# Attention over sorted edges: the first 384 destinations summed densely from the count strips, the rest by sparse groups

### Which function is being tuned?

```python
dst = jnp.minimum((3125 * jax.random.uniform(key, (50000,)) ** 2.0).astype(jnp.int32), 99999)
_o = jnp.argsort(dst, stable=True)
src, dst = src[_o], dst[_o]

def _L0_gnn_ref(h, W, attn, edge_src, edge_dst):        # h = layernorm(x)
    a_src, a_dst = attn[0][:64], attn[0][64:]
    for hd in range(4):
        z = h @ W[hd].T
        e = leaky_relu((z @ a_src)[edge_src] + (z @ a_dst)[edge_dst], 0.01)
        m = segment_max(e, edge_dst)
        ex = jnp.exp(e - m[edge_dst])
        den = segment_sum(ex, edge_dst)
        alpha = ex / jnp.maximum(den[edge_dst], 1e-09)
        outs.append(segment_sum(alpha[:, None] * z[edge_src], edge_dst))
    return jnp.concatenate(outs, axis=1)
```

### Which lines change?

The range stage also computes the first group that holds an edge to a destination of 384 or more, and the edge loop starts there. The windows of the earlier groups leave the loop. The first three tiles of destinations are summed densely instead: for each of the 25 source tiles, ScalarE loads a strip of `adj` and the tile's rows, makes the two exponentials of both slopes for 384 destinations and four heads, VectorE takes their maximum and multiplies by the counts, and TensorE adds twelve matmuls into two banks. Two source tiles go into each of the first 13 groups. Indices now come through a small buffer, since the start is dynamic; the matmuls that only signalled are dropped; and the one-hot buffers come free by a signal of TensorE in place of ScalarE's.

```diff
+                do(e.tensor_scalar(word_w, wl[0:1, ROWS:2 * ROWS], float(DENSE), 1000.0, ALU.is_lt, ALU.mult))
+                do(e.tensor_tensor(word_w, word_w, K.count[0:1, 0:ROWS], ALU.add))
+                do(e.tensor_reduce(from_c[:, 0:1], word_w, AX, ALU.min))
+                do(e.tensor_scalar(K.first_g[:, 0:1], from_c[:, 0:1], float(4 * (GROUPS - DENSE_TURNS - 2)), None, ALU.min))
+                do(e.tensor_scalar(K.first_g[:, 0:1], K.first_g[:, 0:1], 2, None, ALU.arith_shift_right))
...
+                do(e.tensor_scalar(before_w, before_w, from_c[:, 1:2], 0.0, ALU.subtract, ALU.max))
...
-WORD = (32, 1024)
+GROUPS = NCH // 4
+DENSE = 3
+DENSE_TURNS = (T + 1) // 2
...
+        def groups(e, first_g, body, left_over):
+            body(0, "first", False)
+            with e.Fori(1, DENSE_TURNS) as r:
+                body(r, "both", False)
+            left_over()
+            with e.Fori(DENSE_TURNS, last_turn(e)) as r:
+                body(some(r), None, False)
+            body(some(last_turn(e)), None, True)
...
             def _(e):                                                  # SyncE
                 e.dma_start(x[:], tiles_of(K.xres[0:NP, :])).then_inc(x_in, 16)
+                def load_index(r, k):
+                    e.dma_start(index[:, k, :], column(K.src_i, r, first_g, k)).then_inc(index_in[k], 16)
...
+                        e.wait_ge(gathered[k], 16 * CH * (r + 1))
+                        load_index(r + 1, k)
+                        e.wait_ge(summed, c + 1)
+                        load_rows(r + 1, k)
...
+                        e.wait_ge(index_in[k], 16 * (r + 1))           # GpSimd
+                        if late(c, 4):
+                            e.wait_ge(msg_made, c)
+                        for i in range(CH):
+                            e.indirect_dma_start(got[:, k, i, :], None, K.feat, bass.IndirectOffsetOnAxis(ap=index[:, k, i:i + 1], axis=0)).then_inc(gathered[k], 16)
...
-                    e.matmul(lk[k % 2][0:EP, 0:2], zero[:, 0:EP], zero[:, 0:2], start=False, stop=True, skip_group_check=True).then_inc(looked, 1)
...
-                    e.matmul(scratch[:, 0:2], zero[:, 0:P], zero[:, 0:2], start=True, stop=True).then_inc(chunk_done, 1)
+                def dense_sums(t, i, n):                               # TensorE
+                    e.wait_ge(dense_w[i], n)
...
+                    for w in range(DENSE):
+                        for h in range(HEADS):
+                            at = (w * 2 + h % 2) * HF
+                            ins = e.matmul(dn[h // 2][:, at:at + HF], high_e[:, i, h, w * P:(w + 1) * P], z_sb[:, i, h, :], start=False, stop=last, skip_group_check=True)
+                    ins.then_inc(dense_used[i], 1)
...
+                        if dense == "both" and k == 1:
+                            dense_sums(0 if isinstance(r, int) and r == 1 else 2 * r - 2, 1, r)
+                        if dense == "both" and k == 3:
+                            dense_sums(2 * r - 1, 0, r)
...
+                def dense_load(t, i, n):                               # ScalarE
+                    if late(n, 1):
+                        e.wait_ge(dense_used[i], n)
+                    e.dma_start(block_sb[:, i, :], K.adj[bass.ds(t * P, P), 0:DN]).then_inc(block_in[i], 16)
+                    e.dma_start(z_sb[:, i, :, 0:HD], K.feat[bass.ds(t * P, P), 0:D].rearrange("p (h f) -> p h f", h=HEADS)).then_inc(block_in[i], 16)
+                def dense_exps(t, i, heads):
+                    for h in heads:
+                        e.activation(high_e[:, i, h, :], shift[:, 0, h, :], ACT.Exp, bias=K.a_src[:, h, bass.ds(t, 1)])
+                        ins = e.activation(low_e[:, i, h, :], shift[:, 1, h, :], ACT.Exp, bias=a_low[:, h, bass.ds(t, 1)])
+                    ins.then_inc(dense_exp[i], 1)
...
+                        if dense == "both" and k < 2:
+                            if k == 0:
+                                dense_load(2 * r - 1, 0, r - 1)
+                            dense_exps(2 * r - 1, 0, (2 * k, 2 * k + 1))
+                        if dense and k >= 2:
+                            if k == 2:
+                                dense_load(2 * r, 1, r)
+                            dense_exps(2 * r, 1, (2 * k - 4, 2 * k - 3))
...
+                def dense_weights(i, n):                               # VectorE
+                    e.wait_ge(dense_exp[i], 2 * n)
+                    e.tensor_tensor(high_e[:, i, :, :], high_e[:, i, :, :], low_e[:, i, :, :], ALU.max).then_inc(dense_max[i], 1)
+                    e.wait_ge(block_in[i], 32 * n)
+                    e.scalar_tensor_tensor(out=high_e[:, i, :, :], in0=high_e[:, i, :, :], scalar=BIG, in1=block_sb[:, i:i + 1, :].broadcast_to([P, HEADS, DN]),
+                                           op0=ALU.min, op1=ALU.mult).then_inc(dense_w[i], 1)
...
-                            e.wait_ge(evicted, p + 1 + 3 * again)
+                            e.wait_ge(hot_used, p + 1 + 3 * again)
...
+                        if dense == "both" and k == 0:
+                            dense_weights(1, r)
+                        if dense == "both" and k == 2:
+                            dense_weights(0, r)
+                groups(e, first_g, body, lambda: dense_weights(1, DENSE_TURNS))
                 e.wait_ge(all_in, 1)
+                for i in range(2):
+                    sums = dn[i][:, 0:2 * DENSE * HF].rearrange("p (w h f) -> p w h f", h=2, f=HF)
+                    link(e.tensor_copy(acc[:, 0:DENSE, 2 * i * HD:2 * (i + 1) * HD].rearrange("p w (h f) -> p w h f", h=2), sums[:, :, :, 0:HD]))
+                    link(e.tensor_copy(acc[:, 0:DENSE, D + 2 * i:D + 2 * i + 2], sums[:, :, :, HD]))
```

More of the change, by code:

```diff
@@ L486, in edge_ranges @@
         line = ph.sb("line", [1, 4, ROWS])
+        from_c = ph.sb("from_c", [1, 2])
         lo_i = ph.sb("lo_i", [EP, ETILES], I32)
@@ L596, in _ @@
                 do(e.tensor_tensor(before_w, before_w, many_w, ALU.subtract))
+                do(e.tensor_scalar(word_w, wl[0:1, ROWS:2 * ROWS], float(DENSE), 1000.0, ALU.is_lt, ALU.mult))
[3 more added lines that the diff above has]
+                do(e.tensor_scalar(K.first_g[:, 0:1], K.first_g[:, 0:1], 2, None, ALU.arith_shift_right))
+                do(e.tensor_copy(from_c[:, 0:1], K.first_g[:, 0:1]))
+                do(e.tensor_scalar(K.first_g[:, 1:2], from_c[:, 0:1], -1.0, float(GROUPS - 1), ALU.mult, ALU.add))
+                do(e.tensor_scalar(from_c[:, 0:1], from_c[:, 0:1], 4.0, None, ALU.mult))
+                do(e.tensor_scalar(word_w, K.count[0:1, 0:ROWS], from_c[:, 0:1], None, ALU.is_lt))
+                do(e.tensor_tensor(word_w, word_w, many_w, ALU.mult))
+                do(e.tensor_reduce(from_c[:, 1:2], word_w, AX, ALU.add))
+                do(e.tensor_scalar(before_w, before_w, from_c[:, 1:2], 0.0, ALU.subtract, ALU.max))
                 do(e.scalar_tensor_tensor(out=word_w, in0=many_w, scalar=32.0, in1=first_w, op0=ALU.mult, op1=ALU.add))
@@ L1225, in edge_attention @@
     BF16, FP16 = mybir.dt.bfloat16, mybir.dt.float16
-    GROUPS = NCH // 4
     V = 2 * HEADS
+    DN = DENSE * P
+    HF = HD + 1
     with Phase(nc, "att") as ph:
@@ L1235, in edge_attention @@
         table = ph.sb("table", [P, T, V, 3], BF16)
-        zero = ph.sb("zero", [P, P], BF16)
+        zero = ph.sb("zero", [P, 512], BF16)
         rows = ph.sb("rows", [P, 4, EC], FP16)
+        index = ph.sb("index", [EP, 4, CH], I32)
         got = ph.sb("got", [EP, 4, CH, FW])
@@ L1243, in edge_attention @@
         sa, sb_, sm = (ph.sb(n, [EP, 4, CH, HEADS]) for n in ("sa", "sb", "sm"))
+        shift = ph.sb("shift", [P, 2, HEADS, DN])
+        a_low = ph.sb("a_low", [P, HEADS, T])
+        high_e, low_e = ph.sb("high_e", [P, 2, HEADS, DN]), ph.sb("low_e", [P, 2, HEADS, DN])
+        block_sb = ph.sb("block", [P, 2, DN])
+        z_sb = ph.sb("z", [P, 2, HEADS, HF])
         lk = [ph.ps(f"lk{i}") for i in range(2)]
         ag = [ph.ps(f"ag{k}") for k in range(4)]
-        scratch = ph.ps("scratch")
+        dn = [ph.ps(f"dn{i}") for i in range(2)]
         numbered, tabled, zeroed, x_in, stored, tick, passed = (ph.sem(n) for n in ("numbered", "tabled", "zeroed", "x_in", "stored", "tick", "passed"))
         row_in = [ph.sem(f"row_in{k}") for k in range(4)]
+        index_in = [ph.sem(f"index_in{k}") for k in range(4)]
         gathered = [ph.sem(f"gathered{k}") for k in range(4)]
[L1250 to L1253, removed]
+        hotT_made, hotT_used, summed, scored, exp_made, msg_made = (
+            ph.sem(n) for n in ("hotT_made", "hotT_used", "summed", "scored", "exp_made", "msg_made"))
+        hot_made, hot_used, agged, evicted, all_in, step, closing, x_made = (
+            ph.sem(n) for n in ("hot_made", "hot_used", "agged", "evicted", "all_in", "step", "closing", "x_made"))
+        spread, shifted, lowered, ones_made, dense_in = (ph.sem(n) for n in ("spread", "shifted", "lowered", "ones_made", "dense_in"))
```

(185 more changed lines are left out.)

4 lines of the change are left out of this document (2 added, 2 removed).

### Where does the old version spend its time?

One profiled execution on the slowest core, in us unless ns is written; L12 is line 12 of the kernel. 1 busy time (PEld: TensorE's weight loads), 2 busy tenths in 40 slices (PEclk: granted clock), 3 DMA queues, 4 the chain that ended last, 5 costly groups with the idle time before them and its releaser, 6 DMA issues. The chain is left out here.

```text
span 4193.0 us, 62838 instructions
## 1 busy us (share of the span) xinstructions
PE 2996.3 (71%) x15734; PEld 2381.9 (57%) x15735; DVE 2071.6 (49%) x4435; ACT 1006.2 (24%) x2382; POOL 1063.4 (25%) x831
## 2 busy tenths in 40 slices
PE   3466555527777774995699779996874895895795
PEld 2233333325555554893255569995874784695785
DVE  6799999964444445345633341113337223534322
ACT  1033344410111111231122113332431222241121
POOL 0000000048888860331000013331000563000363
PEclk9898788756778885998899779998985998996898
DMA  2422343344444434662455536663872774594576
GB/s 72 173 94 99 127 143 133 126 125 102 100 100 100 99 76 184 200 181 76 167 176 181 211 118 183 181 180 96 308 254 84 181 189 124 207 313 173 136 187 191
DMA packets 366752, 644.74 MB, mean 154 GB/s; under 512 B 58284, under 2 KB 292208, under 8 KB 349008
## 3 DMA queue, kind: packets, MB, share of 16 engines
q1 hardware_dynamic: 277008, 538.10, 37.6%
q0 software_dynamic: 89600, 104.92, 12.8%
HBM read 478.29 MB, written 167.39 MB: 154 GB/s over the span
## 5 line engine op out<-in xcount | busy, mean ns | idle before, releaser
L2043 POOL DMA_INDIRECT blk_xg<-xn,gidx x200 | 196.0, 980 | 1465.8 <-POOLq L67 1276.7
L1308 POOL DMA_INDIRECT att_got<-feat,edges_src_i x400 | 528.2, 1320 | 133.7 <-issue 114.5
L2079 PE MATMUL blk_h<-blk_xT,blk_w 128*128 128x128 f32 x4608 | 556.8, 278 | 0.0
L2079 PEld LDWEIGHTS blk_h<-blk_xT,blk_w 128*128 128x128 f32 x4608 | 539.6, 195 | 0.5
L2121 ACT ACTIVATE blk_hidT<-blk_h,blk_w 128x128 f32<-128x128 f32 x1152 | 328.4, 368 | 870.5 <-PE blk_h L2079 870.5
L2089 PE MATMUL blk_y<-ffn_w,blk_hidT 128*128 x2304 | 530.2, 379 | 0.0
L755 PE MATMUL cnt_acc<-cnt_hot_cell,cnt_hot_src 125*128 x1216 | 292.6, 396 | 259.5 <-DVE cnt_hot_cell L862 257.8
L2054 POOL DMA_INDIRECT xres<-blk_y,sidx x200 | 316.9, 1584 | 586.5 <-DVE blk_y L2157 400.7
L1336 PE MATMUL att_ag<-att_msg,att_hot 125*128 125x260 f32 x992 | 339.6, 501 | 159.0 <-DVE att_hot L1443 151.3
L2089 PEld LDWEIGHTS blk_y<-ffn_w,blk_hidT 128*128 128x128 f32 x2304 | 422.6, 190 | 49.9 <-issue 0.7
L2154 DVE TENSOR_TENSOR blk_y<-blk_y,ffn_b 128x256 f32<-128x256 f32 x200 | 85.0, 425 | 723.7 <-PE blk_y L2089 718.3
(11 more groups left out here) (352 smaller groups left out, 3935.4 us busy)
## 6 DMA issues: line engine op xcount, KB each, us to landing
blk_w<-in_L_w1b SPq DMA_DIRECT2D x88, 1028.0 KB
blk_w<-in_L_w1b SPq DMA_DIRECT2D x112, 514.0 KB
agg_block<-adj SPq DMA_DIRECT2D x50, 832.0 KB, 4.4
adj<-cnt_strip SPq DMA_DIRECT2D x25, 1600.0 KB, 7.1
adjT<-cnt_counts SPq DMA_DIRECT2D x25, 1600.0 KB, 10.5
agg_block<-adj SPq DMA_DIRECT2D x50, 768.0 KB, 4.1
agg_block<-adjT SPq DMA_DIRECT2D x25, 832.0 KB, 4.2
agg_feat<-feat SPq DMA_DIRECT2D x150, 128.0 KB, 4.4
```

The source lines that it names most:

```text
L1308: e.indirect_dma_start(got[:, k, i, :], None, K.feat, bass.IndirectOffsetOnAxis(ap=K.src_i[:, t:t + 1], axis=0)).then_inc(gathered[k], 16)
L2043: e.indirect_dma_start(xg[:, b % B4, :], None, K.xn, bass.IndirectOffsetOnAxis(ap=K.gidx[:, b:b + 1], axis=0)).then_inc(gathered[b % B4], 16)
L2079: ins = e.matmul(h_ps[s][c // 4][:, (c % 4) * 128:(c % 4 + 1) * 128], w1[:, s4, h * F + c * 128:h * F + (c + 1) * 128], xT[:, s, h, :], st ...
```

### What were the times without the change?

| what | value |
|---|---|
| time, median of 3 | 4194.92 us |
| profiled execution: time, span | 4194.74 us, 4193.0 us |
| TensorE, VectorE, ScalarE, GpSimd busy | 71%, 49%, 24%, 25% of the span |
| gathers of the attention stage, first and last start | 896.2 to 1556.6 us |
| gathers: count, busy, idle before | 400, 528.2 us, 133.7 us |
| one-hot sums on TensorE, records, busy | 992, 339.6 us |

### What happened to the run time?

Faster: a run takes 2.7% less time than it did.

The kernel with the change takes 4081.28 us (median of four, 4076.95 to 4084.30), the one before 4193.57 us in the same session: a ratio of 0.973 (95% interval 0.9713 to 0.9747), 112 us gained. The forecast was 4045 us in a range of 3995 to 4110. The profiled execution took 4084.30 us, with a span of 4082.6 us.

A forecast was written before the change was run, and what follows sets the result against it. GpSimd was taken to pace edge attention at 6.6 us a chunk; about 50 chunks at 7.8 and 18 at 6.6 make 509 us for 660, less 13 us: net gain near 140 us, 4045 us, range 3995 to 4110.

The forecast's parts named there:

- Fewer chunks on GpSimd: Edge attention loop: 32 chunks leave at 6.6 us each, taking 211 us off GpSimd, the pacing engine.
- TensorE takes over with the dense matmuls: Dense chunks of the edge loop: TensorE needs 7.5 to 8 us, beyond GpSimd's 6.6; about 50 chunks at 7.8 us.
- start and end: Attention stage: index loads queued behind the x load delay the first gather; range words and closing copies add; about 13 us.
- The better case: Edge attention stage: with TensorE's clock kept high, eight records in 2.31 us, the gain is up to 195 us.
- half a dense tile: TensorE per dense chunk: 2.4 us, from 4.8 us a tile for 12 float matmuls of two records, held by weight loads.
- a hand-over: Dense chunk: about a microsecond from VectorE to TensorE, added to TensorE's time.
- the forecast's floor: GpSimd in the edge loop: a chunk of four gathers takes 6.6 us whatever the other engines do.
- way to slower: Dense chunks: in-order waits from ScalarE through VectorE to TensorE add up, 11 us a chunk, 4210 us; slower overall given 0.05.

### Why was the prediction right, and where its steps failed?

**What it forecast.** Fewer chunks on GpSimd, which set the pace, saves 211 us; about 50 chunks then run at 7.8 us because TensorE takes over with the dense matmuls; start and end cost 13 us. These terms make 138 us, 4057 us; the forecast was put 12 us lower, at 4045, without a term for it. The better case that it named, 195 us gained with TensorE's clock kept high, did not come: the granted clock was 0.83 over chunks 36 to 82 in both kernels. Measured: 4081 us, 112 us gained, inside the range.

**The main cause of the gain is the 32 chunks that left, and it was read correctly.** The pacing engine before was GpSimd: four gathers of 1.33 us with 0.30 us between make 6.5 us a chunk. The 32 chunks took 205 us in the trace of before, and with the dense work left out entirely, but the loop begun at the same later group, the kernel took 3986 us, 209 us below the 4195 of before. (Its first message comes 14 us later than before, and 18 us are won in the loop and behind it, so the agreement with 205 is partly chance.) The dense work gives 95 us of that back, some 10 us of which lie in later stages that the cut doesn't touch.

**Start and end.** 13 us were forecast for the longer word chain, the index loads behind the load of x, and the closing copies. The trace has 6.3 us until the stage opens, uncertain by some 5 us from one execution to the next, and 6.0 us more until the first message: 12 us, though nearly nothing at the close.

**The step that failed: that TensorE sets the pace of the dense chunks.** The forecast added TensorE's busy times, 4.8 us for a chunk as before and 2.4 us for half a dense tile, and a hand-over, and found 7.8 us a chunk. The measured 8.19 us is near it by luck. With eleven of twelve dense matmuls left out the kernel gained 11 us of 95, and TensorE was at 76% in the dense stretch. The term was also too large: the 24 records of a tile take 2.8 to 3.4 us for 24 of the 25 tiles and 5.4 us for the last, where 4.8 was assumed throughout. Ahead of the last TensorE stood idle 3.9 us, and its granted clock there was 0.50, the lower of its two levels; during the one shown here it was 1.00:

```profile
1162.96 2.79 PE L1437 MATMUL att_dn<-att_z,att_high_e 128*128 128x65 f32 x24
```

**What costs 1.5 us a chunk instead is two things, both seen on GpSimd.** Between the same chunks GpSimd's time for one rises from 6.55 to 8.07 us. 0.62 us of this are the gathers themselves, 5.95 us for four in place of 5.33. 0.89 us are waits for a free buffer. So the forecast's floor failed too, that a chunk takes GpSimd 6.6 us whatever the other engines do.

The first belongs to VectorE's two dense passes: cut to 32 elements, they leave the gathers at 5.28 us and the waits at 0.89; no other single cut shortens the gathers. In the timeline of the changed kernel:

```profile
1148.32 1.21 POOL L1382 DMA_INDIRECT att_got<-feat,att_index  x1 [0.30 <-issue]
1148.96 1.76 DVE L1577 TENSOR_TENSOR att_high_e<-att_high_e,att_low_e 128x1536 f32<-128x1536 f32 x1 [1.43 <-ACT att_low_e L1496]
1149.84 1.97 POOL L1382 DMA_INDIRECT att_got<-feat,att_index  x1 [0.30 <-issue]
1150.83 1.76 DVE L1580 SCALAR_TENSOR_TENSOR att_high_e<-att_high_e,att_block 128x1536 f32<-128x1536 f32 x1
...
1152.11 1.56 POOL L1382 DMA_INDIRECT att_got<-feat,att_index  x1 [0.30 <-issue]
...
1156.44 1.21 POOL L1382 DMA_INDIRECT att_got<-feat,att_index  x1 [0.30 <-issue]
```

The gather that begins at 1149.84, in the first pass, ends 1.09 us after that pass; the one that begins at 1152.11, in the second, ends 1.08 us after it. They take 1.97 and 1.56 us. The one that had begun before the first pass, and the one where VectorE does nothing, take 1.21. In the whole stage 47 gathers began during one of the passes and took 30 us more in all than at 1.21 us each. Over 46 chunks the 0.62 us make 29 us, most of the 35 us that cutting the passes won. The Trainium skill, page "SBUF — State Buffer", section "Who interferes with whom", says that a VectorE instruction with two SBUF inputs contends with a GpSimd instruction that reads SBUF; both passes have two SBUF inputs, and the trace agrees: a gather that begins during a pass is held up until after its end. The section also infers that a `tensor_tensor` need not hold up descriptor generation; here the first pass is a `tensor_tensor`, and gathers with their indices in SBUF that began during it were held all the same. In which of their steps they were held, no run shows.

The second belongs to TensorE and ScalarE together. Cutting TensorE's sums brings the waits from 0.89 to 0.52 us a chunk, cutting ScalarE's exponentials to 0.42, cutting both to 0.20; cutting VectorE's passes leaves them at 0.89. ScalarE's order has the exponentials between the copy of a chunk's sums and the exponent that a later message needs, and TensorE's order has the dense sums ahead of the next lookups. So each added piece delays the round that makes a message, though each engine has idle time. The forecast named this in-order round only as its way to slower, at 11 us a chunk and 4210 us (4217 by its own figures); it is real, and smaller.

Cutting both won 29 us; the gathers, grown to 6.10 us a chunk, then leave GpSimd all but full, since with fewer waits more of them begin beside a VectorE instruction (104 of 272 took over 1.3 us, in place of 88). With all three cut the kernel took 4013.6 us: 28 us of the 95 remain, 24 of them in the loop, and those are waits, loads and order rather than work.

**What was not foreseen: the stall where the dense part ends.** Two chunks take 30.3 us in place of 15.7. The last exponentials stand behind the copies of a chunk with two destination tiles, and VectorE, which has its last dense pass ahead of the next message, stands still for them, 7.65 us, and GpSimd 15.8 us. It is mostly an effect of the order: with the work of all three engines cut the two chunks still took 24.8 us, and VectorE stood still 6.4 us for the exponentials.

**The sum.** 205 us off; 76 us back in the pace of 46 chunks (60 were forecast, 1.2 us x 50), 15 us in the stall (none was), 12 us at the start (13 were), and 8 us won in other places (2.7 + 4.4 + 1.3, the chunks behind the dense part, the rest of the kernel, and chunk 32 to 36). Against the 138 us that the forecast's terms make, the pace and the stall are what is missing, 16 + 15 us; the chunks that left were worth 6 us less, and the other 8 us and 1 us at the start make up for that.

What stays open: what exactly the 0.3 us a chunk are that remain with the work cut, 0.22 us of it waits and 0.08 us longer gathers on GpSimd. The added loads on ScalarE's queue, its waits before them and the short instructions that stayed were not parted from one another; the index loads are not it, since the run without dense work has them too.

### What carries over to other kernels?

When the pacing engine is relieved by work given to the others, add the new work not to each engine's busy time alone but to the round of hand-overs that makes the next buffer: with no engine above 76%, the dense chunk still grew from 6.5 to 8.2 us. And look at what the new instructions share with the engine that paced: VectorE passes over two SBUF operands made GpSimd's gathers 12% longer, since a gather that begins during one is held until it ends. Where extra work ends in the middle of a loop, look at what its last piece waits for; one such stall cost 15 us here.

### What did the runs show of the hardware?

An indirect gather of 125 rows of 260 floats holds GpSimd 1.21 us when VectorE does nothing, in all kernels here. What lengthens one is a VectorE instruction with two SBUF inputs that is running when the gather begins: a dense pass, the message multiplication or the comparison behind it. In the changed kernel 88 of the 272 gathers took over 1.3 us. One is the first of the stage; the other 87 all began during such an instruction, and each ended 1.08 to 1.10 us after it did. Of the 159 that began during none, all but the first took 1.21 to 1.25 us, also where such an instruction began while they ran. In the kernel before, 88 of the 92 gathers over 1.3 us began during such an instruction, with the same 1.08 to 1.10 us. A few that began within 0.12 us of the instruction's start were not held. So the loss depends on where in the instruction the gather begins, and a long instruction can hold one for nearly its whole length: the longest gather beside a dense pass took 2.71 us. That two such instructions often stand in a row beside a long gather follows from this, since a gather that is held runs on past the end of the first.
